# Causal attention of a decoder's second layer: sums with the values stationary and turned back, output projection behind the keys'

## The chip, the cores and the metric

The kernel runs on one core of a Trainium2 chip. The metric is the device time of one execution in microseconds, the median of several runs. TensorE is PE, VectorE DVE, ScalarE ACT, GpSimd POOL, SyncE SP.

## The reference

Two decoder layers over 8 sequences of 128 positions and width 256, each with self-attention, cross-attention and a feed-forward part, and a layer norm behind every residual sum. The change touches only the self-attention of the second layer (layer 1), which has 16 heads of 16:

```python
qkv = x @ W_qkv.T + b_qkv
q, k, v = (to_heads(t) for t in jnp.split(qkv, 3, axis=-1))   # 16 heads of 16
scores = jnp.einsum('bnqd,bnkd->bnqk', q, k) * scale
scores = jnp.where(causal, -jnp.inf, scores)
attn = jax.nn.softmax(scores, axis=-1)
out = jnp.einsum('bnqk,bnkd->bnqd', attn, v)
...
x = layernorm(x + out @ W_out.T + b_out)
```

Layer 0 before it has 32 heads of 64, a cross-attention of 32 heads of 8 and 16 experts; behind the stage in question come layer 1's cross-attention over all keys (quantised) and its feed-forward part.

## The kernel before, in words

One tile is one sequence: 128 positions on the partitions, `TILES` = 8. Layer 1 goes in passes over all tiles. The first pass has `STEPS_A` = 11 steps and is a pipeline in software: step `i` works on up to four tiles, `p = i` (its projections), `s = i - 1` (scores, softmax, sums), `q = i - 2` (heads divided, output projection, norm, second query projection, quantised queries) and `r = i - 3` (stacked queries turned). Each engine's order in a step is written out by hand in a loop of its own (`for i in range(STEPS_A)`), with semaphores between. Two lists, `transposes1()` and `projections1()`, give the order of the transposes through the two banks of `ps_t` and of the projections through the two banks of `ps_p`; a transpose or projection waits until the one before the last has been read. Transposes are `turn(...)` on PE (line 1618 in a helper) and evacuated on ACT with `turned(...)` (line 790); projections are `project(...)` (line 1602).

The 16 heads of a tile are 4 groups (`G1`) of 4 heads (`GH`), handled as two pairs of groups. A pair goes: `causal_scores` on PE (mask and scores into `ps_s`), `shift_pair` on DVE (row maximum and subtraction, lines 1397 and 1402), `exps` on ACT, `causal_turns` on PE (the probabilities transposed), evacuation `probs_turned` on ACT, and `causal_sums` on PE. The sums of one head are one product with the turned probabilities as the stationary operand and the values as the moving one, 128 columns wide (of which 17 count: 16 values and a column of ones that gives the softmax's divisor). The result lies with positions on the partitions, so `take` on DVE (lines 1411 and 1412) divides it straight out of `ps_o`. Then `o1` (the heads) is turned and projected to `out1`, `norm_in` adds residual and bias and takes mean and variance (line 1378 on), POOL raises the variance to the power -0.5 (line 762), `norm_out` (line 1390) writes `x4`, which is turned and projected to `q2`, and `queries` (lines 1427 to 1439) quantises it in a chain of short operations on DVE. In steps 2 to 10 DVE also rounds a piece of the feed-forward weights to fp8 (`round_fp8`, lines 1271 to 1277); this fills the place between the second `shift_pair` and `queries`.

Layer 0's cross-attention already has the other form of sums (line 1683): values stationary, 9 columns, four heads on four strips of 32 columns (`PAD`), the sums copied to SBUF by ACT (line 797), turned back and evacuated.

The names of tiles in the profile are those of the memory they lie in: `kdup`, `att` and `res` hold the heads or the residual of a lane, `bigT` the turned queries and keys, `w_qkv` the layer's weights, `w_moe` the store of layer 1's small tiles.

Of the kernel before, what the change touches and what calls it, by code (L numbers as in the profile page):

```python
# [21 lines left out]
ALU = mybir.AluOpType  # L22
# [170 lines left out]
def transposes1():  # L193
    keys = []
    for i in range(STEPS_A):
        p, s, q, r = at_a(i)
        keys += [("x3", p), ("o1", q), ("qs", r)]
        keys += [("p", None if s is None else G1 * s + g) for g in (0, 1)] + [("x4", q), ("qk0", p)]
        keys += [("p", None if s is None else G1 * s + g) for g in (2, 3)] + [("qk1", p)]
    keys += STARTED  # L200
    for j in range(IB):
        n, x = beside(j)
        keys += [("oq", n), ("x5", x)]
    return [(key, n) for key, n in keys if n is not None]


def projections1():
    keys = []
    for i in range(STEPS_A):
        p, s, q, r = at_a(i)  # L210
        keys += [("q1", p), ("out1", q), ("k1", p), ("v1", p), ("q2", q)]
    keys += [("av", t) for t in range(TILES)]
    keys += [("out2", t) for t in range(TILES)] + [("down", t) for t in range(HT + 2)]
    return [(key, n) for key, n in keys if n is not None]
# [78 lines left out]
def decoder(nc, a, mid, keys_dram, values_dram, out, debug=6):  # L293
    ctx = ExitStack()
    with ctx:
# [226 lines left out]
        taken1 = sem("taken1")  # L522
        q2_ready = sem("q2_ready")
# [54 lines left out]
        tmp5 = free.take(LANES, D)  # L578
        tts, gs, fuse, tmpf = squares, ropes[:, 0:2, :], probs[:, 0:2, :], probs[:, 2:4, :]
# [193 lines left out]
        def _(act):  # L773
# [150 lines left out]
            for i in range(STEPS_A):  # L924
                p, s, q, r = at_a(i)
                if p is not None:
                    turned("x3", p, lane_of(p).xinT, D)
                if q is not None:
                    turned("o1", q, lane_of(q).attT, D)
                if r is not None:  # L930
                    turned("qs", r, stackTs[:, r])
                if s is not None:
                    exps(s, 0)
                    probs_turned(s, 0)
                if q is not None:
                    turned("x4", q, lane_of(q).x4T, D)
                if s is not None:
                    exps(s, 1)
                if p is not None:
                    turned("qk0", p, lane_of(p).qkT[:, 0:4, :])  # L940
                if s is not None:
                    probs_turned(s, 1)
                if p is not None:
                    turned("qk1", p, lane_of(p).qkT[:, 4:8, :])
# [50 lines left out]
        def _(dve):  # L995
# [410 lines left out]
            def take(q):  # L1406
                lane = lane_of(q)
                o1 = ps_o[:, q % 2, 0:H1 * (HD1 + 1)].rearrange("p (a m d) -> p m a d", a=4, d=HD1 + 1)
                r1x = recips[:, q % 2, 0:H1].rearrange("p (m a) -> p m a", a=4)
                dve.wait_ge(L1.summed, G1 * q + G1)  # L1410
                link1(nc.vector.reciprocal(r1x, o1[:, :, :, HD1]))
                nc.vector.tensor_tensor(lane.att.rearrange("p (m a d) -> p m a d", a=4, d=HD1), o1[:, :, :, 0:HD1],
                                        r1x.unsqueeze(3).broadcast_to([P, H1 // 4, 4, HD1]), ALU.mult)\
                    .then_inc(taken1, 1)
# [27 lines left out]
            for i in range(STEPS_A):  # L1442
                p, s, q, r = at_a(i)
                if q is not None:
                    take(q)
                if s is not None:
                    shift_pair(s, 0)
                if p is not None:
                    add_bias(p, 0)
                if q is not None:  # L1450
                    norm_in(N4, q, "out1", xins[q % XINS], more=b_out1)
                if p is not None:
                    add_bias(p, 1)
                if q is not None:
# [133 lines left out]
        def _(pe):  # L1588
# [71 lines left out]

            def group_sum(L, b, g, dst, v):
                pe.wait_ge(L.trans_taken, L.t.done(0, ("p", g)))
                for i in range(GH):
                    ins = nc.tensor.matmul(dst(i), probsT[:, g % 2, i * P:(i + 1) * P], v(i), start=True, stop=True)
                ins.then_inc(L.summed, 1)
# [229 lines left out]
            def causal_sums(s, pair):  # L1895
                w = HD1 + 1
                for G in (G1 * s + 2 * pair, G1 * s + 2 * pair + 1):
                    group_sum(L1, 0, G, lambda n: wide(ps_o[:, s % 2, :], GH * (G % G1) + n, w),
                              lambda n: wide(lane_of(s).v_wide, head1(G % G1, n), w))

            for i in range(STEPS_A):
# [7 lines left out]
                if q is not None:  # L1909
                    pe.wait_ge(taken1, q + 1)  # L1910
                    turn("o1", q, lambda k: lane_of(q).att[:, k * P:(k + 1) * P], KD)
# [4 lines left out]
                if p is not None:  # L1916
                    turned("x3", p)
                    project(L1, ("q1", p), lane_of(p).xinT, w_qkv1, 0, D)
                if q is not None:
                    turned("o1", q)  # L1920
                    project(L1, ("out1", q), lane_of(q).attT, w_out1, 0, D)
                if s is not None:
                    causal_turns(s, 0)
                if p is not None:
                    project(L1, ("k1", p), lane_of(p).xinT, w_qkv1, D, D)
                if s is not None:
# [4 lines left out]
                    if s >= 2:  # L1931
                        pe.wait_ge(taken1, s - 1)
# [208 lines left out]
```

## Time and profile before

| | |
|---|---|
| median of 3 runs | 1586.13 us (1580.53 to 1587.86) |
| the profiled execution's own time | 1585.61 us |
| its span, first to last instruction | 1583.7 us |
| busy, share of the span: PE, DVE, ACT, POOL | 85%, 68%, 44%, 7% |
| mean granted TensorE clock | 0.888 of full speed |
| first pass of layer 1, from the first scores to the second pass's first ones | 1111 to 1264 us |

Busy shares are means over the whole span. The first pass is some 153 us of it, about a tenth, and has limits of its own. A step of it is recognised by its row maxima on DVE (line 1397): four in each step, the first two close together.

### The profile page before, as it was taken

Reading aid. Unit: us, or ns where it says so; the run is one execution under the profiler, and the core shown is the slowest. Engines: PE = TensorE matmul, PEld = TensorE weight load, DVE = VectorE, ACT = ScalarE, POOL = GpSimd, SP = SyncE. Lnnn points to the kernel's source line nnn. Section 1 sums busy time; section 2 is a strip of 40 time slices with the busy share of each in tenths; the row PEclk is TensorE's granted clock in tenths of the full one; section 3 lists DMA queues with packets and bytes.
Section 4 is the critical chain, followed back from the end, with each engine's and each line's share of the span. In section 5 each row is a group of like instructions: output and inputs, shape, how many; then the busy total and the mean of one; then the engine's idle time right before and its main releaser. Section 6 shows DMA issues by size and latency. Waiting matters only on the chain.

```text
span 1583.7 us, 24579 instructions
## 1 busy us (share of the span) xinstructions
PE 1339.4 (85%) x9229; PEld 881.4 (56%) x9234; DVE 1078.7 (68%) x2477; ACT 692.6 (44%) x1286; POOL 112.0 (7%) x95
## 2 busy tenths in 40 slices
PE   3868998998998999899899899999899678887576
PEld 1635765765765676576576567656777422222334
DVE  4458567556846756755684675564788789888577
ACT  1325434523632543452363254252444288787332
POOL 2020011002002001100200200000000000000001
PEclk9989999999999999999999999999999755555589
DMA  8200100100100010010010003100200089899300
GB/s 335 89 11 13 57 7 14 56 10 14 56 11 4 13 57 7 14 56 11 14 56 11 1 13 119 56 16 9 90 8 8 1 154 162 160 170 152 55 1 28
DMA packets 174517, 83.97 MB, mean 53 GB/s; under 512 B 137920, under 2 KB 170048, under 8 KB 173888
## 3 DMA queue, kind: packets, MB, share of 16 engines
q1 hardware_dynamic: 173248, 82.03, 21.1%
q8 instruction: 75, 1.23, 0.3%
q10 hardware_dynamic: 1152, 0.36, 0.1%
q14 instruction: 42, 0.34, 0.1%
HBM read 43.57 MB, written 5.24 MB: 31 GB/s over the span
## 4 chain that ended last, share of the span: by engine, by line
PE 47%; DVE 28%; issue 6%; ACT 6%; DMA 5%; POOL 1%; DVEq 0%; POOLq 0%; ACTq 0%
PE ps_p L1602 11%; PE ps_t L1618 10%; PE ps_s L1799 6%; DMA w_moe<-w_moe 5%; DVE w_moe L1491 4%; PE ps_o L1836 3%; DVE probs L1084 3%; PE ps_o L1679 3%; DVE row_max L1090 2%; PE ps_o L1799 2%; PE ps_p L1656 2%; PE ps_o L1683 2%; PE ps_t L1627 2%; PE ps_s L1656 1%; DVE probs L1075 1%
## 5 line engine op out<-in xcount | busy, mean ns | idle before, releaser
L1618 PE MATMUL ps_t<-ident,probs 128*128 128x128 f32 x1072 | 176.0, 286 | 27.6 <-ACT probs L820 11.3
L820 ACT ACTIVATE probs<-probs 128x512 f32<-128x512 f32 x192 | 120.9, 630 | 150.1 <-DVE probs L1084 150.1
L1618 PEld LDWEIGHTS ps_t<-ident,probs 128*128 128x128 f32 x1072 | 123.1, 144 | 79.6 <-issue 39.2
L790 ACT ACTIVATE probsT<-ps_t 128x512 f32<-128x512 f32 x232 | 136.4, 588 | 45.3 <-PE ps_t L1618 43.6
L1799 PE MATMUL ps_s<-w_moe,xbT 128*128 128x352 f32 x352 | 128.7, 492 | 0.0
L1985 PEld LDWEIGHTS ps_p<-vals,w_moe 128*128 128x128 f16 x1024 | 37.4, 106 | 149.6 <-DMA w_moe<-w_moe 140.5
L1602 PE MATMUL ps_p<-w_qkv,xinT 128*128 128x512 f32 (+1 forms) x240 | 115.0, 608 | 3.1 <-DVE ropes L1112 2.4
L743 POOL TENSOR_TENSOR rms<-mean_sq,neg_half 128x8 f32<-128x8 f32 x40 | 79.3, 1982 | 362.2 <-DVE mean_sq L1116 362.2
L1305 DVE SCALAR_TENSOR_TENSOR vals<-vals,ps_s 128x176 f32<-128x176 f32 x88 | 29.6, 336 | 106.6 <-ACT vals L871 104.8
L1799 PEld LDWEIGHTS ps_s<-w_moe,xbT 128*128 128x128 f32 x352 | 70.0, 207 | 36.8 <-issue 17.4
L1618 PE MATMUL ps_t<-ident,big 128*128 128x128 f32 x416 | 60.0, 281 | 32.8 <-DVE big L1131 32.5
L790 ACT ACTIVATE bigT<-ps_t 128x512 f32<-128x512 f32 (+1 forms) x128 | 67.6, 555 | 42.2 <-PE ps_t L1618 39.2
L1985 PE MATMUL ps_p<-vals,w_moe 128*128 128x16 f16 x1024 | 48.9, 177 | 40.7 <-DMA w_moe<-w_moe 38.1
L871 ACT ACTIVATE vals<-ps_s 128x176 f32<-128x176 f32 x88 | 27.9, 317 | 115.4 <-PE ps_s L1799 115.4
L1618 PEld LDWEIGHTS ps_t<-ident,big 128*128 128x128 f32 x416 | 48.4, 143 | 50.6 <-DVE big L1131 42.3
L1679 PE MATMUL ps_o<-v_all,probsT 128*128 128x128 f32 x512 | 73.4, 289 | 2.8 <-DVE big L1146 2.8
L790 ACT ACTIVATE w_out<-ps_t 128x512 f32<-128x512 f32 x48 | 27.9, 596 | 107.4 <-PE ps_t L1618 107.4
L1836 PE MATMUL ps_o<-w_moe,bigT 128*128 128x256 f32 x288 | 71.5, 385 | 1.3 <-ACT bigT L790 1.3
L1679 PEld LDWEIGHTS ps_o<-v_all,probsT 128*128 128x128 f32 x512 | 65.5, 200 | 6.5 <-DVE big L1146 5.4
L1836 PEld LDWEIGHTS ps_o<-w_moe,bigT 128*128 128x128 f32 x288 | 56.5, 197 | 21.6 <-issue 8.7
L1602 PEld LDWEIGHTS ps_p<-w_qkv,xinT 128*128 128x128 f32 x240 | 46.2, 205 | 38.2 <-issue 33.1
L1602 PE MATMUL ps_p<-w_out,bigT 128*128 128x256 f32 x256 | 59.5, 381 | 6.3 <-issue 6.3
(312 smaller groups left out, 2723.3 us busy)
## 6 DMA issues: line engine op xcount, KB each, us to landing
w_out<-in_wT_out SPq DMA_DIRECT2D x8, 2048.0 KB, 8.4
w_moe<-in_wT_gu SPq DMA_DIRECT2D x1, 5632.0 KB, 19.9
w_moe<-in_wT_down SPq DMA_DIRECT2D x1, 2816.0 KB, 27.0
w_qkv<-in_wT_qkv SPq DMA_DIRECT2D x1, 2048.0 KB, 9.5
keys<-keys2T SPq DMA_DIRECT2D x8, 256.0 KB, 2.0
keys2T<-keys SPq DMA_DIRECT2D x1, 2048.0 KB, 10.1
w_moe<-w_moe SPq DMA_TRANSPOSE x128, 3.3
w_qkv<-in_wT_qkv SPq DMA_DIRECT2D x2, 512.0 KB, 8.1
```

Of the source, the lines that this page charges most:

```text
L743: nc.gpsimd.tensor_tensor(rms[:, c % 2, :], mean_sq[:, c % 2, :], neg_half[:], ALU.pow)\
L790: nc.scalar.activation(dst, src.bitcast(BF16) if dst.dtype == BF16 else src, ACT.Copy)\
L820: nc.scalar.activation(probs[:, at % 4, :], probs[:, at % 4, :], ACT.Exp).then_inc(L0.exped, 1)
L1084: nc.vector.tensor_tensor(q, q if is_masked(ahead) else scores_of(last), row_max[:, last % 4, :].unsqueeze(2).broadcast_to([P, GH, P]), AL ...
L1491: link1(nc.vector.tensor_reduce(max2[:, 0, h:h + 1], flat(shared_scores(u)[:]), X, ALU.max))
L1602: ins = nc.tensor.matmul(ps_p[:, n % 2, 0:width], xTi[:, k, :], w[:, k, col:col + width], start=(k == 0), stop=(k == last - 1))
L1618: ins = nc.tensor.transpose(dst[:, i * P:(i + 1) * P], src(i), ident_b[:] if bf else ident[:])
L1656: ins = nc.tensor.matmul(score_bank(at + j)[:, i * P:(i + 1) * P], q, k, start=kind == "x", stop=kind == "x" or i == GH - 1)
L1679: ins = nc.tensor.matmul(ps_o[:, 1, i * WIDE:(i + 1) * WIDE], turned_probs, wide(v0_wide, head0(g, i) // 4, HD0 + 1), start=True, stop=True)
L1799: ins = nc.tensor.matmul(ps_e[e % XB][:, 0:2 * F], xT[2][:, k, :], w_gu[:, k, 2 * F * e:2 * F * (e + 1)], start=(k == 0), stop=(k == KD - 1))
L1836: ins = nc.tensor.matmul(ps_d[:, 0:D], hT_block(k), w_down[:, k, :], start=(k == 0), stop=(k == FB - 1))
L1985: ins = nc.tensor.matmul(ps_p[:, av % 2, h * HD1:(h + 1) * HD1], n2T[:, v % TURNS, n * P:(n + 1) * P].bitcast(FP16), vals2[:, n, h * HD1:( ...
```

## The change

The sums of a group become four products with the values stationary (17 columns of `lane.v`) and the turned probabilities moving, each written to its own strip of 32 partitions of `ps_o`. They lie there with the heads' columns on the partitions, so ACT copies them to SBUF (`oT1`, in `squares`), PE turns them back (`os`, four transposes), ACT evacuates them to `o_back1`, and `take` reads from there. A new semaphore `sums1_ready` tells of the copy. In the order of the engines:

- PE: `os` is turned where `o1` was; `o1` is turned behind the first pair's probabilities, and `out1` is projected behind the keys `k1`, where it was ahead of the probabilities' turns. `ps_o` is free when the copy is done, no longer when `take` is.
- DVE: `take` stands behind the first `shift_pair` instead of ahead of it; the key bias stands ahead of `norm_in` instead of between `norm_in` and `norm_out`.
- ACT: the copy stands first in the step, the evacuation of `os` where that of `o1` was, that of `o1` ahead of `x4`'s.

```diff
--- before.py
+++ after.py
@@ -194,8 +194,8 @@
     keys = []
     for i in range(STEPS_A):
         p, s, q, r = at_a(i)
-        keys += [("x3", p), ("o1", q), ("qs", r)]
-        keys += [("p", None if s is None else G1 * s + g) for g in (0, 1)] + [("x4", q), ("qk0", p)]
+        keys += [("x3", p), ("os", q), ("qs", r)]
+        keys += [("p", None if s is None else G1 * s + g) for g in (0, 1)] + [("o1", q), ("x4", q), ("qk0", p)]
         keys += [("p", None if s is None else G1 * s + g) for g in (2, 3)] + [("qk1", p)]
     keys += STARTED
     for j in range(IB):
@@ -208,7 +208,7 @@
     keys = []
     for i in range(STEPS_A):
         p, s, q, r = at_a(i)
-        keys += [("q1", p), ("out1", q), ("k1", p), ("v1", p), ("q2", q)]
+        keys += [("q1", p), ("k1", p), ("out1", q), ("v1", p), ("q2", q)]
     keys += [("av", t) for t in range(TILES)]
     keys += [("out2", t) for t in range(TILES)] + [("down", t) for t in range(HT + 2)]
     return [(key, n) for key, n in keys if n is not None]
@@ -520,6 +520,7 @@
         L0, L1 = Layer(sem, "0", T0, P0), Layer(sem, "1", T1, P1)
         N0 = Norms(sem, "0", res, stats, mean_var, rstd)
         taken1 = sem("taken1")
+        sums1_ready = sem("sums1_ready")
         q2_ready = sem("q2_ready")
         s2 = sem("s2")
         max2_ready = sem("max2_ready")
@@ -576,6 +577,8 @@
                  Region(flat(w_qkv1))]
         fusep = [homes[b // 5].take(3, HALF, dt=BF16) for b in range(2 * IB)]
         tmp5 = free.take(LANES, D)
+
+        oT1, o_back1 = squares[:, 0, :], squares[:, 1, :]
         tts, gs, fuse, tmpf = squares, ropes[:, 0:2, :], probs[:, 0:2, :], probs[:, 2:4, :]
         N4, N5, N6 = (Norms(sem, f"_{n}", *zip(*((r, rest.take(6), rest.take(2), rest.take(1)) for r in pair)))
                       for n, pair in ((4, (res[:], dups.take(D))), (5, (xa[:], dups.take(D))),
@@ -923,16 +926,24 @@
 
             for i in range(STEPS_A):
                 p, s, q, r = at_a(i)
+                if q is not None:
+                    act.wait_ge(L1.summed, G1 * q + G1)
+                    if q:
+                        act.wait_ge(L1.trans, L1.t.done(0, ("os", q - 1)))
+                    nc.scalar.activation(oT1, ps_o[:, q % 2, :], ACT.Copy).then_inc(sums1_ready, 1)
                 if p is not None:
                     turned("x3", p, lane_of(p).xinT, D)
                 if q is not None:
-                    turned("o1", q, lane_of(q).attT, D)
+                    if q:
+                        act.wait_ge(taken1, q)
+                    turned("os", q, o_back1)
                 if r is not None:
                     turned("qs", r, stackTs[:, r])
                 if s is not None:
                     exps(s, 0)
                     probs_turned(s, 0)
                 if q is not None:
+                    turned("o1", q, lane_of(q).attT, D)
                     turned("x4", q, lane_of(q).x4T, D)
                 if s is not None:
                     exps(s, 1)
@@ -1405,12 +1416,13 @@
 
             def take(q):
                 lane = lane_of(q)
-                o1 = ps_o[:, q % 2, 0:H1 * (HD1 + 1)].rearrange("p (a m d) -> p m a d", a=4, d=HD1 + 1)
-                r1x = recips[:, q % 2, 0:H1].rearrange("p (m a) -> p m a", a=4)
-                dve.wait_ge(L1.summed, G1 * q + G1)
+
+                o1 = o_back1.rearrange("p (g i d) -> p g i d", g=G1, i=GH)
+                r1x = recips[:, q % 2, 0:H1].rearrange("p (g i) -> p g i", g=G1)
+                dve.wait_ge(L1.trans_taken, L1.t.done(0, ("os", q)))
                 link1(nc.vector.reciprocal(r1x, o1[:, :, :, HD1]))
-                nc.vector.tensor_tensor(lane.att.rearrange("p (m a d) -> p m a d", a=4, d=HD1), o1[:, :, :, 0:HD1],
-                                        r1x.unsqueeze(3).broadcast_to([P, H1 // 4, 4, HD1]), ALU.mult)\
+                nc.vector.tensor_tensor(lane.att.rearrange("p (i g d) -> p g i d", i=GH, g=G1), o1[:, :, :, 0:HD1],
+                                        r1x.unsqueeze(3).broadcast_to([P, G1, GH, HD1]), ALU.mult)\
                     .then_inc(taken1, 1)
 
             def add_bias(p, i):
@@ -1441,17 +1453,15 @@
 
             for i in range(STEPS_A):
                 p, s, q, r = at_a(i)
+                if s is not None:
+                    shift_pair(s, 0)
                 if q is not None:
                     take(q)
-                if s is not None:
-                    shift_pair(s, 0)
                 if p is not None:
                     add_bias(p, 0)
+                    add_bias(p, 1)
                 if q is not None:
                     norm_in(N4, q, "out1", xins[q % XINS], more=b_out1)
-                if p is not None:
-                    add_bias(p, 1)
-                if q is not None:
                     norm_out(N4, q, x4s[:, q])
                 if s is not None:
                     shift_pair(s, 1)
@@ -1657,12 +1667,6 @@
                                                stop=kind == "x" or i == GH - 1)
                         if i == GH - 1:
                             ins.then_inc(L0.scores, 1)
-
-            def group_sum(L, b, g, dst, v):
-                pe.wait_ge(L.trans_taken, L.t.done(0, ("p", g)))
-                for i in range(GH):
-                    ins = nc.tensor.matmul(dst(i), probsT[:, g % 2, i * P:(i + 1) * P], v(i), start=True, stop=True)
-                ins.then_inc(L.summed, 1)
 
             def head_sums(group):
                 kind, t, g = group
@@ -1893,10 +1897,16 @@
                     turn("p", G, lambda n: probs[:, G % 4, n * P:(n + 1) * P], GH)
 
             def causal_sums(s, pair):
-                w = HD1 + 1
+                lane = lane_of(s)
                 for G in (G1 * s + 2 * pair, G1 * s + 2 * pair + 1):
-                    group_sum(L1, 0, G, lambda n: wide(ps_o[:, s % 2, :], GH * (G % G1) + n, w),
-                              lambda n: wide(lane_of(s).v_wide, head1(G % G1, n), w))
+                    g = G % G1
+                    turned("p", G)
+                    for i in range(GH):
+
+                        ins = nc.tensor.matmul(ps_o[PAD * i:PAD * i + HD1 + 1, s % 2, g * P:(g + 1) * P],
+                                               lane.v[:, head1(g, i), :], probsT[:, G % 2, i * P:(i + 1) * P],
+                                               start=True, stop=True)
+                    ins.then_inc(L1.summed, 1)
 
             for i in range(STEPS_A):
                 p, s, q, r = at_a(i)
@@ -1907,8 +1917,8 @@
                     pe.wait_ge(ld_mid[p % XINS], 16 * (p // XINS) + 16)
                     turn("x3", p, lambda k: xins[p % XINS][:, k * P:(k + 1) * P], KD)
                 if q is not None:
-                    pe.wait_ge(taken1, q + 1)
-                    turn("o1", q, lambda k: lane_of(q).att[:, k * P:(k + 1) * P], KD)
+                    pe.wait_ge(sums1_ready, q + 1)
+                    turn("os", q, lambda n: oT1[:, n * P:(n + 1) * P], GH)
                 if r is not None:
                     pe.wait_ge(q2_ready, r + 1)
                     turn("qs", r, lambda n: lane_of(r).stack[:, 2 * n:2 * n + 2, :].rearrange("p a b -> p (a b)"), 8,
@@ -1916,20 +1926,23 @@
                 if p is not None:
                     turned("x3", p)
                     project(L1, ("q1", p), lane_of(p).xinT, w_qkv1, 0, D)
+                if s is not None:
+                    causal_turns(s, 0)
+                if q is not None:
+                    pe.wait_ge(taken1, q + 1)
+                    turn("o1", q, lambda k: lane_of(q).att[:, k * P:(k + 1) * P], KD)
+                if p is not None:
+                    project(L1, ("k1", p), lane_of(p).xinT, w_qkv1, D, D)
                 if q is not None:
                     turned("o1", q)
                     project(L1, ("out1", q), lane_of(q).attT, w_out1, 0, D)
                 if s is not None:
-                    causal_turns(s, 0)
-                if p is not None:
-                    project(L1, ("k1", p), lane_of(p).xinT, w_qkv1, D, D)
-                if s is not None:
                     causal_scores(s, 1)
                     if s == 0:
 
                         pe.wait_ge(L0.proj_taken, P0.done(0, ("down", LAST)))
                     if s >= 2:
-                        pe.wait_ge(taken1, s - 1)
+                        pe.wait_ge(sums1_ready, s - 1)
                     pe.wait_ge(L1.proj_taken, L1.p.done(0, ("v1", s)))
                     causal_sums(s, 0)
                 if p is not None:
```

## Rows read from the trace of the kernel before

**Rows 1.** The page, part 4: shares of the chain that ended last, by engine.
```profile
PE 47%; DVE 28%; issue 6%; ACT 6%; DMA 5%; POOL 1%; DVEq 0%; POOLq 0%; ACTq 0%
```

**Rows 2.** Busy time of the engines in one steady step of the pass.
```profile
core 0: us, PE busy (x) PEld busy (x) DVE busy (x) ACT busy (x) POOL busy (x), PEclk, DMA share, GB/s
...
1163.50:1181.00 17.50, 15.98 (x126) 13.03 (x126) 14.91 (x39) 7.56 (x15) 0.55 (x1) 1.00 0.03 8
```

**Rows 3.** Chain of waits of one step: start us, us, what.
```profile
1183.85 0.64 ACT probs L915
...
1184.53 0.66 PE ps_t L1618 x4
1185.19 0.86 PE ps_p L1602 x4
...
1187.58 1.98 PE ps_o L1664 x16
...
1190.42 0.23 PE ps_t L1618 x2
...
1193.36 0.88 PE ps_p L1602 x4
```

**Rows 4.** Timeline of the same step, VectorE: start, us, instruction, idle before.
```profile
1180.95 0.68 DVE L1397 TENSOR_REDUCE row_max<-ps_s 128x4 f32<-128x512 f32 x1
...
1183.73 0.41 DVE L1420 TENSOR_TENSOR v_all<-ps_p,w_qkv 128x256 f32<-128x256 f32 x1
...
1184.06 0.41 DVE L1378 TENSOR_TENSOR kdup<-ps_p,xin 128x256 f32<-128x256 f32 x1
...
1186.09 0.42 DVE L1420 TENSOR_TENSOR v_all<-ps_p,w_qkv 128x256 f32<-128x256 f32 x1 [0.28 <-PE ps_p L1602]
...
1187.61 0.69 DVE L1397 TENSOR_REDUCE row_max<-ps_s 128x4 f32<-128x512 f32 x1 [0.72 <-PE ps_s L1885]
...
1190.80 0.42 DVE L1271 TENSOR_SCALAR w_out<-w_out 128x512 fp8e4<-128x512 f32 x1
...
1194.33 0.42 DVE L1427 TENSOR_TENSOR w_moe<-ps_p,w_qkv 128x256 f32<-128x256 f32 x1 [0.54 <-PE ps_p L1602]
...
1197.88 0.25 DVE L1411 RECIPROCAL recips<-ps_o 128x16 f32<-128x16 f32 x1
...
1198.51 0.68 DVE L1397 TENSOR_REDUCE row_max<-ps_s 128x4 f32<-128x512 f32 x1
```

**Rows 5.** Timeline of TensorE in layer 0, sums side by side on columns.
```profile
1049.88 0.60 PE L1618 MATMUL ps_t<-ident,probs 128*128 128x128 f32 x4
1050.41 0.41 PE L1683 MATMUL ps_o<-probsT,v_all 128*9 128x128 f32 x8
1050.75 0.82 PE L1627 MATMUL ps_t<-ident_b 128*128 128x512 bf16 x3
```

**Rows 6.** The evacuation's line: duration ns min/median/max, first and last start, forms.
```profile
L790 ACT ACTIVATE probsT<-ps_t x232: 578/589/601, 52.5 to 1243.8; 128x512 f32<-128x512 f32 x116
...
L790 ACT ACTIVATE attT<-ps_t x16: 366/384/384, 184.8 to 1516.5; 128x256 f32<-128x256 f32 x16
...
L790 ACT ACTIVATE w_moe<-ps_t x8: 1024/1024/1025, 1146.9 to 1264.0; 128x1024 bf16<-128x1024 bf16 x8
```

**Rows 7.** Timeline of steps 8 and 9: VectorE, and TensorE's output projection.
```profile
1233.61 0.68 DVE L1397 TENSOR_REDUCE row_max<-ps_s 128x4 f32<-128x512 f32 x1
...
1248.78 0.25 DVE L1411 RECIPROCAL recips<-ps_o 128x16 f32<-128x16 f32 x1
...
1250.88 2.02 PE L1602 MATMUL ps_p<-w_qkv,kdup 128*128 128x256 f32 x4
```

**Rows 8.** Layer 0, after a gap: TensorE's timeline, and the granted clock by stretches.
```profile
226.45 1.10 PE L1618 MATMUL ps_t<-ident,kdup 128*128 128x128 f32 x8 [2.13 <-DVE kdup L1129]
...
227.00:228.00 1.00, 0.60 (x6) 0.39 (x5) 1.00 (x4) 0.80 (x2) 0.29 (x1) 0.94 0.00 0
228.00:229.00 1.00, 1.00 (x4) 0.95 (x5) 0.97 (x3) 0.37 (x2) 0.00 (x0) 0.50 0.00 0
```

## The prediction

> **What bounds the kernel now.** I read the page's shares of the chain first: TensorE 47%, VectorE 28% over the whole run [rows 1]. That average covers stages with other limits, so I went to the one stage that the edit touches, the first pass of layer 1, and read a table of stretches, one per step. A steady step lasts 17.5 us and both engines are nearly full: PE is busy 15.98 us, DVE 14.91, ACT only 7.56 [rows 2]. Which of the two sets the step can't be told from such sums, only from the order.
>
> The chain of waits through one step shows how the time is handed round [rows 3]: DVE shifts the scores of the first pair, ACT takes the exponential, PE turns it (0.66), projects the keys (0.86), scores the second pair (until 1187.58, so 1.52), sums the first pair (1.98), projects the values, turns x4 (0.23); then the second exponentials, the second query projection, and back to DVE's chain on the queries. In the timeline of the same step [rows 4] I call T the start of the first row maximum (1180.95); the next T is 1198.51, so the step is 17.56 us. The brackets are DVE's waits: 0.28 for the keys' projection, 0.72 for the second scores, 0.54 for the query projection, 1.54 us in all. DVE has almost no room. Anything that makes DVE wait more than 1.54 us in a step lengthens the step, and work taken from PE can return at most those 1.54 us.
>
> **The change, part by part.** Every time below is counted from T.
>
> *Sums.* Before, a pair of groups takes 1.98 us on PE, 3.96 us in a step [rows 3]. After, values are stationary and four heads go side by side. The trace has that form in layer 0: a group (8 records, 9 columns each) starts at 1050.41 and the next work at 1050.75, so 0.34 us [rows 5]. Here there are 17 columns, still within one strip of 32. Bounds: 0.34 and the present 0.99 us a group; I take 0.34, the row of the same form. PE saves 3.96 - 1.36 = 2.60 us a step. The new turn of the sums costs PE 0.53 us (four transposes, 1049.88 to 1050.41 [rows 5]). Net -2.1 us of PE work a step.
>
> *Copy and back-turn.* ACT gains two operations of 128x512 out of PSUM, 0.59 us each (the copy and the evacuation of `os`) [rows 6]. Their cover: PE ends the second pair's sums some 2.3 us before T (queries take 3.55 us from 1194.33 to 1197.88 [rows 4]; in that time PE does the key turn 0.53, the sums 0.68 and the first scores 1.52, as long as the second ones in [rows 3]: 2.73). The copy is done by T - 1.7, the `os` turn by T, its evacuation by T + 0.6. `take` now stands behind `shift_pair(s, 0)` and starts at T + 2.78 (1183.73 [rows 4]). So about 2 us of slack; cost 0. Behind these two in ACT's queue stand the 1.02 us evacuation of `qs` and the first exponential; `qs` waits for the queries in both kernels, so the exponential slips by some 0.2 us, and the second one, which counts, does not.
>
> *`take` moved.* Before, it stood between queries and T (1197.88 to 1198.51 [rows 4]): 0.63 us off the head of the loop. It now falls into a DVE wait.
>
> *Output projection moved behind the keys'.* This is what decides. Before, `o1` was turned and projected while DVE still shifted; `norm_in` started at T + 3.11 (1184.06 [rows 4]), at once. Now PE, which works in order, must first have the second exponential turned. Turn starts at T + 3.58 (1184.53), + 0.66, + `o1` turn 0.23, + keys 0.86, + output projection 0.87 (taken as the keys'): it ends at T + 6.20 [rows 3, 4]. DVE meanwhile has `take` 0.63, two bias additions of about 0.35, and nothing else: of 3.46 us between T + 2.78 and T + 6.24 it idles about 2.1. Behind the waiting `norm_in` everything of the step is queued on DVE: `norm_in` and `norm_out` with GpSimd's power in between (1184.06 to 1186.89, less 0.08 by which one operation starts before the last has ended: 2.74 or so, in which the key bias used to lie and now nothing does), the second shifts and the value bias (1187.61 to 1190.80, 3.19), the rounding (1190.80 to 1193.79, less the same overlap: 2.92), the queries (3.55) [rows 4]. With `norm_in` at T + 6.24, T to T is 6.24 + 2.74 + 3.19 + 2.92 + 3.55 = 18.64 us, against 17.56: **+1.08 a step**. The three old waits are gone in this: the second scores are ready at T + 7.7, before DVE gets to them at T + 9.0.
>
> Is PE or ACT later than that? v1 ends at T + 6.20 + 1.52 + 0.68 + 0.87 = 9.27, x4 is ready at 9.0. The second shifts end at T + 11.85; exponential 0.64, the `qk0` evacuation 0.59, turn 0.66 and query projection 0.88 with the handing over between them end at about T + 14.7, before DVE's 15.1. With sums at 0.99 instead of 0.34 only the 9.27 moves, to 10.6, still ahead of the exponentials that are waited for: both bounds cost nothing. So PE's saving buys nothing: DVE is late next.
>
> *The whole pass.* T of step 2 comes 0.63 earlier (`take`, 1197.88 to 1198.51 in [rows 4], is no longer ahead of it, and step 1 is otherwise as before). Six steady intervals, 2 to 8: + 6.5. Step 8 has no keys; before, T to `take` is 15.17 us (1233.61 to 1248.78 [rows 7]) and DVE hardly waits. After: p1 turned at 4.24, its evacuation 0.59 and that of `o1` 0.38 [rows 6] allow the projection at 5.25, end 6.12; then 0.04 + 2.74 + 2.85 + 2.92 + 3.55 give 18.2: + 3.0. Step 9: ACT evacuates `qs` (1.02 [rows 6]) ahead of `o1`, which came first before; from `take` to the projection was 2.10 us (to 1250.88 [rows 7]), now about 2.6: + 0.5. Sum: -0.63 + 6.5 + 3.0 + 0.5 = **+9.4 us**. Later stages are the same instructions and start later by that. Against the profiled execution, 1585.6 us (span 1583.7), this is 1595.0; against the median of 1586.1, 1595.5.
>
> *The clock.* The granted clock is 1.00 through all steady steps. After, PE has less to do (about 13.9 of 18.6 us), and from v1's end to the query projection (T + 9.3 to T + 13.8) it has 4.5 us of transposes and waits alone, where before it was 2.9 us, 1190.42 to 1193.36. The nearest row: in layer 0 matmuls end near 224.3, then 2.13 us idle, a turn of 8, more turns; the clock is 0.94 in 227 to 228 and 0.50 from 228 [rows 8]. So a fall to the lower level (1.2 GHz) is possible in some steps. What it costs: a projection takes 2.02 us in the timeline at the lower level (1250.88 [rows 7]), where the chain has 0.86 to 0.88 at the full one [rows 3], so by my estimate the query projection ends some 0.9 later against 0.4 of slack, and the sums and scores behind it come later too: 0.5 to 1.5 us for a step that has it. Bounds: none, and all of seven at 1.5, about 10 us. I take two steps at 1, plus 0.5 in step 8 whose PE is emptiest: +2.5. Likeliest time: 1595.5 + 2.5 = **1598.0 us**; this case's own range is 1594 to 1602.
>
> By the Trainium skill (TensorE: Matmul & The Clock Gate, Part 4) transposes do not count as busy for the clock as matmuls do. That speaks against this change, which replaces matmuls by transposes; layer 0's fall after turns fits it, while the unbroken 1.00 of the present steps neither shows nor excludes it. Taken strictly it would put the fall into every step, rival A's time.
>
> **Rivals.**
> A. *The clock falls in nearly every step.* For: the 4.5 us stretch. Against: gaps of PE stay below about 1.6 us each, and 2.9 us of the same sort do not do it today. 1595.5 + 7 x 1.5 = 1606.
> B. *The late projection costs less.* Starts in the timeline lie closer than the chain's durations, and the turn's 0.66 may be hidden in part. If the projection ends at T + 5.8, the step grows by 0.7: -0.6 + 4.1 + 2.6 + 0.5 = +6.6, with the clock whole 1592.7. That is within 0.5% (7.9 us), which is about what a measurement of this kernel can tell from no change.
> C. *PE sets the step, and it gets faster.* For: PE 15.98 of 17.5 us and the largest share of the chain. Price: -2.1 us of PE work, of which DVE's waits let at most 1.54 return, and `take` 0.63 more: 7 steps x 2.1 = 14.7, 1571. The point where it decides: behind the projection DVE has 0.04 + 12.40 us, so the step stays at 17.56 if the projection ends at T + 5.1 and gains only if it ends earlier. PE's queue puts the turn's start at 3.58 and 2.6 us of work behind it.
>
> **Chances.** Forecast 0.62, A 0.12, B 0.20, C 0.06. Slower by over 0.5% (above 1594): 0.74, forecast and A. Within: 0.20. Faster by over 0.5%: 0.06. The range, 1589 to 1604, takes in B and the lower part of A; C and the rest of A are left out.
>
> **What the profile after would show.** Right: T to T of 18.6 to 19.5 us; a DVE wait of about 1.6 us for the keys' and 0.5 for the output projection behind `take`, and 0.66 for GpSimd inside the norm; no wait for the second scores; groups of sums at 0.34; step 8 longer by 3 us. Wrong: T to T below 18.2, or DVE waiting on the `os` evacuation, or a second wait on the query projection (then PE and the clock matter more than I say).

## The result, and the profile after

The changed kernel takes 1606.25 us in the median of four runs (1592.76 to 1607.19), the kernel before 1586.12. The ratio is 1.0117, interval 1.0066 to 1.0167. Ten more runs of the same kernel gave 1603.54 us and 1.0105 (1.0072 to 1.0138). Slower, as forecast, but by 17 to 20 us instead of 12, and the first median lies outside the range of 1589 to 1604.

The first pass of layer 1 can be measured apart from the rest, from its first causal scores to the first shared scores of the pass behind it. Before, in TensorE's timeline:

```profile
1111.17 0.60 PE L1878 MATMUL ps_s<-mask_causal,ident_b 128*128 128x512 bf16 x2 [0.74 <-ACT bigT L790]
...
1263.89 0.60 PE L1974 MATMUL ps_s<-keys2T,w_moe 48*128 48x512 bf16 x1
```

That is 152.7 us. After, the same two moments:

```profile
1102.83 0.61 PE L1882 MATMUL ps_s<-mask_causal,ident_b 128*128 128x512 bf16 x2 [0.74 <-ACT bigT L793]
...
1272.26 0.60 PE L1987 MATMUL ps_s<-keys2T,w_moe 48*128 48x512 bf16 x1
```

The pass takes 169.4 us, 16.7 more. (This execution, at 1592.76 the shortest, reached the pass 8.3 us earlier than the one before, though layer 0 has the same instructions in both, and what follows the pass took 1.3 us less, 318.5 for 319.8 us. More on that at the end.) The page's shares hardly move: TensorE 47%, VectorE 29% [rows 1].

```profile
PE 47%; DVE 29%; issue 6%; ACT 6%; DMA 5%; POOL 1%; DVEq 0%; SPq 0%; POOLq 0%; ACTq 0%
```

The stretch of one step answers to [rows 2]; its columns are the same.

```profile
core 0: us, PE busy (x) PEld busy (x) DVE busy (x) ACT busy (x) POOL busy (x), PEclk, DMA share, GB/s
1158.90:1178.10 19.20, 15.68 (x129) 10.82 (x128) 14.95 (x40) 8.98 (x16) 0.55 (x1) 0.91 0.03 8
```

DVE does as much as before, PE is granted 0.91 of its clock instead of 1.00, and its busy time hides the saving, because products at the lower clock last longer (1.91 us for 1.03, below). VectorE's timeline of the step before that one answers to [rows 4]:

```profile
1139.14 0.68 DVE L1408 TENSOR_REDUCE row_max<-ps_s 128x4 f32<-128x512 f32 x1
...
1141.92 0.24 DVE L1423 RECIPROCAL recips<-squares 128x16 f32<-128x16 f32 x1
...
1144.62 0.42 DVE L1432 TENSOR_TENSOR v_all<-ps_p,w_qkv 128x256 f32<-128x256 f32 x1 [1.66 <-PE ps_p L1612]
1145.57 0.42 DVE L1389 TENSOR_TENSOR kdup<-ps_p,ctxT 128x256 f32<-128x256 f32 x1 [0.53 <-PE ps_p L1612]
...
1147.99 0.41 DVE L1401 TENSOR_SCALAR w_moe<-kdup,w_moe 128x256 f32<-128x256 f32 x1 [0.66 <-POOL w_moe L765]
1148.32 0.68 DVE L1408 TENSOR_REDUCE row_max<-ps_s 128x4 f32<-128x512 f32 x1
...
1155.34 0.43 DVE L1439 TENSOR_TENSOR w_moe<-ps_p,w_qkv 128x256 f32<-128x256 f32 x1 [0.91 <-PE ps_p L1612]
...
1158.89 0.68 DVE L1408 TENSOR_REDUCE row_max<-ps_s 128x4 f32<-128x512 f32 x1
```

The brackets are VectorE's waits. Those foretold are there: 1.66 us for the keys' projection (forecast 1.6), 0.53 for the output projection (0.5), 0.66 for GpSimd inside the norm, none for the second scores. The norm begins at T + 6.43 (6.24). And there is one that the sum had not: 0.91 us for the query projection. T to T is 19.75 us. PE's timeline and the clock by stretches show where the 0.91 comes from. The last two rows are the same place two steps on, with the clock whole:

```profile
1146.99 0.63 PE L1906 MATMUL ps_o<-probsT,w_moe 128*17 128x128 f32 x16
1147.55 1.13 PE L1612 MATMUL ps_p<-w_qkv,w_outx 128*128 128x256 f32 x4
1148.52 0.38 PE L1628 MATMUL ps_t<-ident,w_moe 128*128 128x128 f32 x2
...
1150.52 0.66 PE L1628 MATMUL ps_t<-ident,probs 128*128 128x128 f32 x4 [1.18 <-ACT probs L918]
...
1152.49 1.04 PE L1628 MATMUL ps_t<-ident,probs 128*128 128x128 f32 x4 [1.31 <-ACT bigT L793]
1153.32 1.91 PE L1612 MATMUL ps_p<-w_qkv,w_outx 128*128 128x256 f32 x4
...
1191.84 0.63 PE L1628 MATMUL ps_t<-ident,probs 128*128 128x128 f32 x4 [1.31 <-ACT bigT L793]
1192.30 1.03 PE L1612 MATMUL ps_p<-w_qkv,w_outx 128*128 128x256 f32 x4
```

```profile
1151.00:1152.00 1.00, 0.17 (x2) 0.00 (x0) 0.97 (x4) 0.77 (x2) 0.00 (x0) 1.00 0.00 0
1152.00:1153.00 1.00, 0.51 (x3) 0.55 (x4) 0.93 (x3) 0.83 (x2) 0.00 (x0) 0.78 0.00 0
1153.00:1154.00 1.00, 1.00 (x5) 0.91 (x4) 0.93 (x3) 0.38 (x1) 0.00 (x0) 0.50 0.08 16
```

From 1148.52 to 1153.32, 4.8 us, PE has only turns and waits (forecast 4.5). After the waits of 1.18 and 1.31 us in it the clock falls to the lower level (1.2 GHz); the turn takes 1.04 us instead of 0.63 and the query projection 1.91 instead of 1.03. Five of the six steady steps have such a fall. In the four of 19.5 to 19.9 us it begins before or with the query projection, and DVE waits 0.58 to 0.95 us for that. In the one of 19.20 us it begins later, at 1173 us, when the projection is already running, and the wait is 0.28 us. The sixth (19.28 us) has none, though its stretch of turns and waits is nearly as long (4.5 us, with the same two waits); there PE is still behind from the fall before.

The new sums cost what the row of layer 0 [rows 5] had said: the timeline above has a pair of groups, 16 records, in 0.63 us (at 1146.99), and the line's own row shows the form, 17 columns.

```profile
L1906 PE MATMUL ps_o<-probsT,w_moe x256: 272/273/421, 1111.0 to 1253.9; 128*17 128x128 f32 x128
```

Step 8 is the costliest single one: T at 1236.72, the next `take` at 1257.04, 20.3 us against 15.2 before [rows 7].

```profile
1236.72 0.68 DVE L1408 TENSOR_REDUCE row_max<-ps_s 128x4 f32<-128x512 f32 x1
...
1241.99 2.07 PE L1612 MATMUL ps_p<-w_qkv,attT 128*128 128x256 f32 x4 [0.69 <-ACT attT L793]
...
1244.17 0.42 DVE L1389 TENSOR_TENSOR res<-ps_p,xin 128x256 f32<-128x256 f32 x1 [3.96 <-PE ps_p L1612]
...
1253.49 0.42 DVE L1439 TENSOR_TENSOR w_moe<-ps_p,w_qkv 128x256 f32<-128x256 f32 x1 [0.74 <-PE ps_p L1612]
...
1257.04 0.24 DVE L1423 RECIPROCAL recips<-squares 128x16 f32<-128x16 f32 x1
```

The projection starts at T + 5.27 (forecast 5.25), but at the lower clock: 2.07 us, and DVE waits 3.96 us for it. The clock is below 1.00 from the row of 1241 us, just ahead of it, to that of 1254 us.

### The profile page after: what moved, and what is told of

It is laid out like the page before. It is cut to its first block, busy times and chain, and to the rows that moved or that the text cites. A ratio compares the mean times of both kernels' runs of the same rounds, so it can differ in the third digit from the quotient of the medians.

```text
span 1590.8 us, 24681 instructions
## 1 busy us (share of the span) xinstructions
PE 1334.3 (84%) x9261; PEld 864.7 (54%) x9266; DVE 1078.8 (68%) x2477; ACT 703.2 (44%) x1302; POOL 112.1 (7%) x95
## 4 chain that ended last, share of the span: by engine, by line
PE 47%; DVE 29%; issue 6%; ACT 6%; DMA 5%; POOL 1%; DVEq 0%; SPq 0%; POOLq 0%; ACTq 0%
PE ps_p L1612 11%; PE ps_t L1628 11%; PE ps_s L1803 6%; DMA w_moe<-w_moe 5%; DVE w_moe L1501 4%; PE ps_o L1840 3%; DVE probs L1095 3%; PE ps_o L1683 3%; PE ps_o L1803 2%; DVE row_max L1101 2%; PE ps_t L1637 2%; PE ps_p L1666 2%; PE ps_o L1687 2%; PE ps_s L1666 1%; DVE probs L1086 1%
## 5 line engine op out<-in xcount | busy, mean ns | idle before, releaser
L1628 PE MATMUL ps_t<-ident,probs 128*128 128x128 f32 x1072 | 177.4, 288 | 42.9 <-ACT probs L918 17.9
L1803 PE MATMUL ps_s<-w_moe,xbT 128*128 128x352 f32 x352 | 121.0, 468 | 0.0
L1803 PEld LDWEIGHTS ps_s<-w_moe,xbT 128*128 128x128 f32 x352 | 66.2, 196 | 33.1 <-issue 12.1
```

The lines of the kernel that those rows point to most:

```text
L1628: ins = nc.tensor.transpose(dst[:, i * P:(i + 1) * P], src(i), ident_b[:] if bf else ident[:])
L1803: ins = nc.tensor.matmul(ps_e[e % XB][:, 0:2 * F], xT[2][:, k, :], w_gu[:, k, 2 * F * e:2 * F * (e + 1)], start=(k == 0), stop=(k == KD - 1))
```

## The experiments

Layer 0 scatters between executions by more than the effects looked for, so beside each ratio stand two measures from the profile: T to T of the steady steps (17.55 us before), and the pass (152.7 us before). Both come from one profiled execution of each kernel, two of the changed kernel and of the last one. The diffs are abridged to the order of the operations.

**The changed kernel again.**

> The changed kernel unaltered, for more times and another profile. In the profile after, the first pass takes 16.7 us more than before (169.4 against 152.7 us from the first causal scores to the first shared ones) while layer 0 ends 8.3 us earlier. Theory 1 (the pass costs all, layer 0's part is chance): in other executions layer 0 ends where it did before (about 1111 us), the pass keeps its 169 us, median 1602 to 1607. Rival (the changed kernel shortens layer 0 for good): layer 0 again ends near 1103 and the median lies near 1593.

1603.54 us, ratio 1.0105 (1.0072 to 1.0138). The profiled execution again was a short one (1590.72): layer 0 ended at 1100.7 us, the pass took 169.4. So the pass's 16.7 us came twice; 1.0105 of 1586.0 is 16.7 us too. Both profiles are of short executions; that the pass takes as long in those of 1601 us and more is inferred from this, not seen. Layer 0's end moves both ways, also in the kernel before, whose runs beside this one went from 1572.5 to 1591.6. That the changed kernel shortens layer 0 is not borne out.

**The order alone.**

```diff
 DVE: -take, shift_pair(s, 0), add_bias(p, 0), norm_in, add_bias(p, 1), norm_out
      +shift_pair(s, 0), take, add_bias(p, 0), add_bias(p, 1), norm_in, norm_out
 PE:  -o1 turn, q1, out1, turns(s, 0), k1        (sums as before, out of group_sum)
      +q1, turns(s, 0), o1 turn, k1, out1
```

> The order of the change (output projection behind the keys', take behind the first shifts, key bias ahead of the norm) with the sums of the kernel before. Theory 1 (the late projection costs 1.1 us a step, the rest of the loss is the clock, which falls in a stretch of turns and waits alone): T to T of 18.6 to 18.9 us with the clock at 1.00, since the long sums fill PE and shorten that stretch from 4.5 to about 3.2 us; 1595 to 1597. Theory 2 (the clock falls because the projection is late, whatever the sums): 19.3 to 19.8 us a step, 1602 to 1606. Rival (the new sums and their way back cost it, the order nothing): 17.6 us a step, 1586.

1598.04 us (1595 to 1597 were expected), 1.0072 (1.0037 to 1.0107); T to T 18.88 to 18.95 us, the pass 165.5 us. VectorE's timeline of a step:

```profile
1150.96 0.68 DVE L1396 TENSOR_REDUCE row_max<-ps_s 128x4 f32<-128x512 f32 x1
...
1157.39 0.43 DVE L1377 TENSOR_TENSOR kdup<-ps_p,ctxT 128x256 f32<-128x256 f32 x1 [0.53 <-PE ps_p L1599]
...
1166.29 0.43 DVE L1426 TENSOR_TENSOR w_moe<-ps_p,w_qkv 128x256 f32<-128x256 f32 x1
...
1169.84 0.68 DVE L1396 TENSOR_REDUCE row_max<-ps_s 128x4 f32<-128x512 f32 x1
```

The norm begins at T + 6.43 as in the changed kernel, nothing waits for the query projection, and the clock is 1.00 up to step 8. So of the pass's 16.7 us the order makes 12.8 by itself, by theory 1's mechanism at a somewhat higher price (1.37 us a step instead of 1.08). Of the 12.8, 8.2 lie in the six steady steps and 5.9 in step 8, which takes 21.1 us from T to `take` with the clock at the lower level in most of it (0.50 in the rows of 1250 to 1258 us); the rest is a little less at both ends. The rival, that the sums are to blame by themselves, falls.

**The new sums alone.**

```diff
 PE:  scores(s, 0), +os turn, x3 turn, o1 turn, qs turn, q1, out1, turns(s, 0), k1, ...
 DVE: take (out of o_back1), shift_pair(s, 0), ...              (the order of before)
```

> The new sums with the order of the kernel before: the sums' turn ahead of x3's, take ahead of the first shifts, output projection ahead of the probabilities' turns. Theory 1: take waits some 0.35 us for the evacuation of the turned sums, the query projection comes 0.5 us earlier; T to T of 17.3 to 17.6 us, no change, 1583 to 1588, if the clock stays. Rival (the new sums cost by themselves, through PE's thinner work and the clock or through the longer way to take): 18.3 us a step or more, 1592 or more.

1586.03 us, 0.9988 (0.9959 to 1.0018): no change. T to T is 17.70 once, then 17.09 to 17.10 five times; the pass takes 153.1 us, since step 8, at the lower clock, gives back 1.9 us and step 1 0.6. DVE's waits in one steady step, where [rows 4] had three:

```profile
DVE row_max L1408 <- PE ps_s L1891: 0.7, 1, 0.7
DVE v_all L1432 <- PE ps_p L1614: 0.3, 1, 0.3
```

The wait of 0.54 us for the query projection is gone and makes the 0.46 us a step. In the steady steps the new sums by themselves help, by nearly as much as DVE waited behind them.

**The clock held up, twice.**

```diff
 causal_turns: -wait exped(G); turn p
               +dummy products x fill; wait exped(G); turn p
 first run: fill 4 ahead of both turns of the second pair; second: 5 ahead of the first only
```

> The changed kernel with four dummy products (identity by 512 columns, result overwritten) ahead of each turn of the second pair's probabilities, where PE waits for the exponentials anyway. Theory 1: the clock stays at 1.00, DVE's wait for the query projection (0.9 us) goes, T to T 18.7 us; 7 us below the changed kernel, 1598 to 1600. Rival (the 0.9 us is PE's queue, not its clock): the fillers lengthen the queue or change nothing, 19.5 us or more a step, 1605 or more.

1601.78 us, 1.0103 (1.0068 to 1.0137). The clock stays at 1.00, but T to T is 19.32 to 19.39 and the pass 168.4: the second four stand behind the evacuation of `qk0` and put 0.87 us ahead of the turn that is waited for (DVE waits 0.41 us for the query projection). Neither theory is told from the other by it, so the fillers went where nothing is queued behind them:

> The changed kernel with five dummy products ahead of the turn of the second pair's first group only, where PE waits 1.2 to 1.4 us for the exponential. In the run with four ahead of each turn the clock stayed at 1.00, but the second four stood behind the evacuation that the turn waits for, and the query projection was late by them. Theory 1 (what the changed kernel's steps lose beyond 18.9 us is the lower clock): clock whole or nearly so, no DVE wait for the query projection, T to T 18.9 to 19.3 us, the pass 165 to 167 us against 169.4. Rival (the loss is in PE's queue whatever the clock): 19.5 us a step and 169 us as in the changed kernel.

T to T 18.93 to 19.00 us, no wait for the query projection, the pass 166.3 us (169.4 in the changed kernel). The ratio, 1.0127 (1.0079 to 1.0176) of four runs, is too coarse to show 3 us. VectorE's timeline of a step, and the clock by stretches of the place in question:

```profile
1146.73 0.68 DVE L1408 TENSOR_REDUCE row_max<-ps_s 128x4 f32<-128x512 f32 x1
...
1153.23 0.42 DVE L1389 TENSOR_TENSOR kdup<-ps_p,ctxT 128x256 f32<-128x256 f32 x1 [0.59 <-PE ps_p L1612]
...
1162.12 0.42 DVE L1439 TENSOR_TENSOR w_moe<-ps_p,w_qkv 128x256 f32<-128x256 f32 x1
...
1165.67 0.68 DVE L1408 TENSOR_REDUCE row_max<-ps_s 128x4 f32<-128x512 f32 x1
```

```profile
1158.20:1161.20 3.00, 1.78 (x13) 1.46 (x13) 2.86 (x7) 2.00 (x4) 0.00 (x0) 1.00 0.02 2
```

With the clock whole the changed kernel has the steps of the order alone, to within 0.05 us. The rest of its loss in the steady steps, 117.4 - 113.9 = 3.5 us over six, is the clock's. Step 8 keeps its fall of the clock in this run (20.3 us), so its share of the clock is not shown by any run.

**Which part of the order.**

```diff
 PE:  -turns(s, 0), o1 turn, k1, out1
      +turns(s, 0), o1 turn, out1, k1           (key bias back inside the norm)
```

> The changed kernel with the output projection ahead of the keys' instead of behind, both still behind the turns; the key bias back inside the norm. Theory 1 (each 0.87 us by which the projection is late goes to the step, since DVE has nothing between): T to T shorter by 0.8 to 0.9 us than the changed kernel, 18.0 to 18.7 us, the pass near 162 to 164 us. Rival (the loss comes from the turns and from take's place, the keys cost nothing): 19.2 us or more, the pass 168 us.

1602.74 us, 1.0101 (1.005 to 1.0153). T to T 18.86 to 18.94 in four steps, 19.13 in the one with a fall of the clock and 19.54 in the next; the pass 166.8 us. Where the clock is whole nothing is gained by going ahead of the keys: theory 1 was wrong here, and so was its rival's 19.2. The timelines of VectorE, ScalarE and TensorE tell why:

```profile
1137.32 0.68 DVE L1408 TENSOR_REDUCE row_max<-ps_s 128x4 f32<-128x512 f32 x1
...
1142.15 0.38 ACT L793 ACTIVATE kdup<-ps_t 128x256 f32<-128x256 f32 x1
1142.58 1.13 PE L1614 MATMUL ps_p<-w_qkv,kdup 128*128 128x256 f32 x4 [0.69 <-ACT kdup L793]
...
1143.75 0.42 DVE L1389 TENSOR_TENSOR kdup<-ps_p,ctxT 128x256 f32<-128x256 f32 x1 [2.61 <-PE ps_p L1614]
```

The turned heads are evacuated on ScalarE behind both groups' probabilities, at T + 4.83; PE now waits 0.69 us for them, where the keys' projection lay before, and the norm begins at T + 6.43, the same as ever. The pass is still 2.7 us shorter than the changed kernel's 169.4. With part of PE's waiting moved forward, its later stretch of turns and waits is 3.6 us here instead of 4.8, and the clock falls in one steady step instead of five:

```profile
1147.56 0.38 PE L1630 MATMUL ps_t<-ident,w_moe 128*128 128x128 f32 x2
...
1151.12 1.03 PE L1614 MATMUL ps_p<-w_qkv,w_outx 128*128 128x256 f32 x4
```

For the norm's start, the place to move was that of the turn:

```diff
 PE and ACT: -turn p0, turn p1, o1 turn
             +turn p0, o1 turn, turn p1         (out1 ahead of k1, take behind the shifts)
```

> The run with the output projection ahead of the keys', and the turn of the divided heads (and its evacuation on ScalarE) moved between those of the first pair's two groups; take still behind the shifts. In that earlier run the projection waited 0.69 us for the evacuation of the turned heads, which stood behind both groups' evacuations, and the norm began at T + 6.43 us, as in the changed kernel. Theory 1 (the step is as long as the norm's start is late, and the start hangs on the turn's place, not on the keys'): the norm begins near T + 5.3, T to T 17.7 to 17.9 us. Rival (with take behind the shifts the step stays near 18.9 us wherever the turn stands): 18.7 us or more.

1594.94 us, 1.009 (1.0062 to 1.0118), the pass 162.2 us. T to T is 18.14 to 18.21 us in four steps (17.7 to 17.9 were expected), 19.46 in one with a fall of the clock, and 18.56 in one without, where the norm starts 0.4 us later behind a projection that was on time; why is not known. In the four the norm begins at T + 5.70 (the forecast of 5.3 forgot that the turn waits for `take`, and p1's turn for the bank), 0.73 us earlier, and the step is 0.7 us shorter than 18.9: one for one, as theory 1 had it.

```profile
1148.22 0.68 DVE L1415 TENSOR_REDUCE row_max<-ps_s 128x4 f32<-128x512 f32 x1
...
1153.92 0.42 DVE L1396 TENSOR_TENSOR kdup<-ps_p,ctxT 128x256 f32<-128x256 f32 x1 [1.87 <-PE ps_p L1621]
...
1166.36 0.68 DVE L1415 TENSOR_REDUCE row_max<-ps_s 128x4 f32<-128x512 f32 x1
```

**Towards a better kernel.** The new sums, the old order, and the keys' projection between the two turns of the first pair:

```diff
 PE:  -turn p0, turn p1, k1
      +turn p0, k1, turn p1
```

> The new sums in the order of the kernel before (17.09 us a step, the pass 153.1 us), with the keys' projection moved between the turns of the first pair's two groups, where PE waits for the second exponential. Theory 1 (of the two DVE waits left, 0.28 for the keys and 0.72 for the second scores, the first goes and the second shrinks by 0.4): T to T 16.5 to 16.7 us, the pass near 150 us, 3 us under the kernel before. Rival (the first bias holds the bank of the projections, so the keys wait for DVE and nothing is gained): 17.1 us.

1580.58 us, 0.9976 (0.9952 to 1.0). T to T 16.80 (one of 18.05 with a fall of the clock), the pass 149.7 us. The wait for the keys is gone, that for the second scores down to 0.44 from 0.72.

> As the run before it in this list, with dummy products where PE waits: four ahead of the turn of the divided heads, three ahead of the first turn of the second pair. Theory 1 (steps 2 and 8 of the sums-only run lost 0.6 and 1.9 us to the lower clock): the clock stays at 1.00 up to step 9, the pass is 2 to 4 us shorter than without the fillers. Rival (the fillers stand in the way of turns that are waited for): the pass as long or longer, steps over 16.8 us.

1580.89 us, 0.9982 (0.9962 to 1.0003); T to T 16.74 to 16.75, the pass 147.3 us, the clock at 1.00 to the end of step 8. A second time:

> The filled kernel of before (new sums, old order, keys between the turns, dummy products) once more, for its times alone: its first pass was 147.3 us against 152.7 of the kernel before, 5.4 us less, while the median lay 3.8 us lower with an interval that reaches to no change. Theory (the pass's 5.4 us are what the whole gains, layer 0's part is scatter of both kernels): ratio of 0.996 to 0.998 again, the pass 147 to 148 us. Rival (the gain is given back elsewhere): the pass the same and the median at or above that of the kernel before.

1579.7 us, 0.9982 (0.9953 to 1.0011), the pass 147.3 us again. In the pass this kernel is 5.4 us shorter than the kernel before, which would be 0.9966; both intervals hold that and no change as well. The pass is shown to be shorter; that the whole is, the times alone don't settle.

## Why the prediction was wrong in size

The direction, the place and, but for one link, the chain of causes held. Two terms were too small, the clock's above all. The sum, by its own steps, against the pass's + 16.7 us:

- *Sums, copy, back-turn, `take`*: right. 0.32 us a group; DVE never waits for `os`. T of step 2 is 16.50 us after the pass's start, 17.12 before: - 0.6, as forecast.
- *The late output projection*: forecast 1.08 us a step, measured 1.37 with the order alone and 1.42 with the clock held up, 8.2 to 8.5 us over six instead of 6.5. Mis-sized by 0.2 to 0.3 us at the norm's start and by up to 0.1 behind it. The term also named the wrong link: "`o1` turn 0.23, keys 0.86" treats PE's queue as the chain, but the keys lay in the shadow of ScalarE's three evacuations, which the sum costed only for step 8. Swapping the two projections therefore doesn't start the norm earlier (the 2.7 us that the pass gained came with fewer falls of the clock), and moving the turn does.
- *Step 8*: forecast + 3.0, measured + 5.15. The projection's start was right to 0.02 us; its length was taken from the full clock. At the lower one it lasts 1.2 us longer (2.07 for 0.87), and DVE waits another 0.74 for the query projection behind it.
- *Step 9*: forecast + 0.5, measured + 0.1 (15.22 against 15.11 us from `take` to the shared scores). The projection begins 2.14 us after `take`, as it did before (2.10); the 2.6 of the sum did not come.
- *The clock*: **this is the step that failed.** Forecast + 2.5 us in all (two steps at 1, 0.5 in step 8); measured 3.5 in the steady steps, and about 2 in step 8 by its two late projections (an estimate from their rows), 5.5 us. The price of a fall, 1 us, was not too low: 3.5 us over five falls are 0.7 each, within the 0.5 to 1.5 given. How often it happens was: five of six steady steps, not two. The sum treated the stretch of 4.5 us as an accident of two steps, where it is in every step of this kernel. Rival A, with its chance of 0.12, had the falls nearly right and their price of 1.5 too high; that its 1606 is the median of the four runs is luck.

For the rule weighed there (the Trainium skill, TensorE: Matmul & The Clock Gate, Part 4), that transposes do not count as busy for the clock: the falls came in stretches of turns and waits, and went away with dummy products (1.00 throughout the steady steps). The order-only kernel kept 1.00 with the same turns in a stretch of 3.2 us (1161.56 to 1164.77 in its timeline), and the changed kernel kept it once through a stretch of 4.5 us. The runs agree with the rule and don't prove it: no run sets the turns apart from the waits between them.

The measured terms, - 0.6 + 8.5 + 3.5 + 5.15 + 0.1 = 16.7 us, make 1602.8 on 1586.1, inside the range, near its upper end. The first median of 1606 lies 3.5 us above that, and ten further runs gave 1603.5. That the 3.5 us are layer 0's scatter, for which the range left no room, is the likely reading; no execution of the changed kernel above 1593 us was profiled, so it is not shown.

## What to carry to other kernels

Where two engines hand a step to and fro, cost a reordering by the start of the first operation that the fuller engine waits for: here, once that engine had no other waits left, 0.73 us of the norm's start were 0.7 us of the step. When looking for what holds that start, follow the operand through every engine's queue, the evacuations too, and not only through that of the engine that computes. Work taken from TensorE can be paid back through its clock when what is left is turns and waits: look at the granted clock of the stretch that gets thinner, and count on a fall in most steps when every step has that stretch; put dummy products only where nothing is queued behind them.

## What was not expected of the hardware

The first causal scores of layer 1 come between 1100.7 and 1115.8 us in twelve profiled executions, with the same instructions of layer 0 ahead of them in all but the names of lines. The granted clock differs between them. The same stretch of 132 us in layer 0, in the kernel before and in the changed one:

```profile
216.00:348.00 132.00, 119.34 (x816) 84.85 (x815) 86.14 (x211) 54.13 (x107) 11.60 (x8) 0.95 0.08 24
```

```profile
216.00:348.00 132.00, 119.30 (x839) 84.55 (x839) 88.55 (x218) 55.71 (x111) 11.61 (x8) 1.00 0.08 24
```

The share before the last two columns is the clock, 0.95 and 1.00; in the same time the one execution has 816 records of products and 211 of VectorE, the other 839 and 218. What makes the clock differ with the same instructions stays open. The scatter of the times, 1570.7 to 1592.6 us for the kernel before over all its runs, is wider than most effects of this study, and is why each is read from the pass.
